# Other half's latent turning placed behind four attention items, idle products in more waits of TensorE, first group's turning one item later

**Profiler page.** The page is one execution under the profiler, slowest core; times in us unless marked ns, Lnnn a source line. Parts: engine busy times, 40 slices in busy tenths (PEclk is TensorE's granted clock), DMA queues, the critical chain, the costliest instruction groups (busy, mean ns, idle before and its releaser), DMA issues.

```text
span 145.2 us, 2306 instructions; the slowest of 8 cores (142.5 to 145.2 us)
## 1 busy us (share of the span) xinstructions
PE 124.5 (86%) x806; PEld 91.7 (63%) x806; DVE 83.3 (57%) x282; ACT 66.5 (46%) x135; POOL 54.3 (37%) x80
## 2 busy tenths in 40 slices
PE   6949988898799769977774999999898868899993
PEld 2525645685589557456363887989696345588663
DVE  0475797697753988599724064121415758566651
ACT  2203350532441515578834298967844158833210
POOL 8452135814000201470914208787772306800000
PEclk9995999999999999999999699999999999999999
DMA  5899899400000000000000000000000000000001
GB/s 101 214 325 333 328 341 263 199 0 0 1 0 5 0 0 2 0 5 0 5 0 0 0 0 0 5 0 0 0 5 0 0 0 0 0 5 2 0 2 36
DMA packets 2382, 7.89 MB, mean 54 GB/s; under 512 B 577, under 2 KB 1394, under 8 KB 1986
## 3 DMA queue, kind: packets, MB, share of 16 engines
q1 hardware_dynamic: 2032, 7.64, 16.7%
q10 hardware_dynamic: 338, 0.10, 0.3%
HBM read 7.61 MB, written 0.13 MB: 53 GB/s over the span
## 4 chain that ended last, share of the span: by engine, by line
PE 41%; DVE 28%; POOL 12%; issue 6%; DMA 5%; ACT 5%; ACTq 1%; DVEq 0%
PE PS L501 4%; PE PS L730 4%; POOL s_gbuf L966 4%; DMA s_ctx_rows<-ctx 4%; DVE s_stat L1123 4%; POOL s_rstd L972 4%; PE PS L585 3%; PE PS L548 3%; PE PS L627 3%; PE PS L596 2%; POOL s_nnk L987 2%; POOL s_gbuf L965 2%; DVE s_mv L1130 2%; PE PS L488 2%; DVE s_X L1227 2%
## 5 line engine op out<-in xcount | busy, mean ns | idle before, releaser
L972 POOL TENSOR_TENSOR s_rstd<-s_ve,s_mhalf 128x2 f32<-128x2 f32 x14 | 9.9, 708 | 41.1 <-DVE s_ve L1133 41.0
L875 ACT ACTIVATE s_pr<-PS,s_shift,s_rnk 128x256 f32<-128x256 f32 x32 | 16.2, 560 | 7.5 <-PE PS L682 7.5
L627 PEld LDWEIGHTS PS<-s_vt,s_pr 128*128 128x128 f32 x128 | 16.7, 200 | 1.8 <-issue 0.9
L627 PE MATMUL PS<-s_vt,s_pr 128*128 128x65 f32 x128 | 17.2, 280 | 0.0
L1109 DVE TENSOR_SCALAR s_gbuf<-s_gbuf 128x512 f16<-128x512 f32 (+1 forms) x9 | 4.1, 459 | 15.9 <-POOL s_gbuf L966 15.9
L444 PE MATMUL PS<-s_idle_src 128*128 128x512 f16 x41 | 11.6, 420 | 1.2 <-DVE s_idle_src L1036 1.2
L813 ACT ACTIVATE s_er<-PS,s_slab 128x256 f32<-128x256 f32 x16 | 7.5, 474 | 10.6 <-PE PS L571 10.6
L1227 DVE SCALAR_TENSOR_TENSOR s_X<-PS,s_comb,s_X 128x128 f32<-128x128 f32 x32 | 9.6, 345 | 4.7 <-PE PS L585 4.5
L987 POOL TENSOR_TENSOR s_nnk<-s_ssk,s_mhalf 128x8 f32<-128x8 f32 x4 | 6.6, 1659 | 11.6 <-DVE s_ssk L1251 11.4
L966 POOL TENSOR_TENSOR s_gbuf<-s_gbuf 128x512 f16<-128x512 f32 (+1 forms) x9 | 9.9, 1103 | 0.8
L898 ACT ACTIVATE s_er<-PS 128x256 f32<-128x256 f32 x17 | 6.5, 384 | 7.6 <-PE PS L435 6.6
(11 more groups left out here) (229 smaller groups left out, 281.2 us busy)
## 6 DMA issues: line engine op xcount, KB each, us to landing
s_gbuf<-slab SPq DMA_DIRECT2D x1, 2176.0 KB, 17.4
s_slab<-slab SPq DMA_DIRECT2D x1, 1360.0 KB, 20.8
s_slab<-slab SPq DMA_DIRECT2D x1, 1024.0 KB, 12.4
s_slab<-slab SPq DMA_DIRECT2D x1, 768.0 KB, 8.1
s_RW<-rows SPq DMA_DIRECT2D x1, 532.0 KB, 6.4
s_slab<-slab SPq DMA_DIRECT2D x1, 516.0 KB, 9.8
s_slab<-slab SPq DMA_DIRECT2D x1, 275.5 KB, 5.7
s_X<-x SPq DMA_DIRECT2D x2, 128.0 KB, 4.3
```

The lines of the kernel that those rows point to most:

```text
L627: last = mm(PV[g][t][:, h % HG * DV:(h % HG + 1) * DV], both(pr[:, n % SLOTS, :], j)[:, tile(t)], vt[:, 2 * kp + j, h, :], start=False, st ...
L875: last = nc.scalar.activation(both(pr[:, k % SLOTS, :], j), both(SIM[SIM_BANK[k]], j), ACT.Exp, bias=shift[:, :], scale=rnk[:, hf, t, hd:h ...
L972: g.tensor_tensor(rstd[:, s, :], ve[:, s, :], mhalf[:, 0:NT], ALU.pow).then_inc(rstd_ready[s], 1)
```

**Old kernel.**

| | us |
|---|---|
| time, median of 3 runs | 147.25 (147.02 to 148.1) |
| profiled execution, its own time | 146.97 |
| its span, slowest core (core 5) | 145.2 |
| spans of the 8 cores | 142.5 to 145.2 |
| busy on core 5: TensorE, VectorE, ScalarE, GpSimd | 124.5, 83.3, 66.5, 54.3 |

**Task.**

```python
x = x + _L0_xattn_ref(_layernorm(x), ctx_1024, ...)      # first layer
x = x + _L0_ffn_ref(_layernorm(x), ...)                  # 8 experts, top 2
x = x + _L1_xattn_ref(ctx_1024, _layernorm(x), mask, ...)
x = x + _L1_ffn_ref(_layernorm(x), ...)                  # 32 experts, top 6, and a shared one

def _L1_xattn_ref(x, latents, mask, ...):
    x, latents = layer_norm(x, ...), layer_norm(latents, ...)
    q = latents @ Wq
    k, v = jnp.split(jnp.concatenate([x, latents], axis=1) @ Wkv, 2, axis=-1)
    q, k, v = map(to_heads, (q, k, v))                   # 8 heads of 64
    q, k = l2norm(q) * q_scale, l2norm(k) * k_scale
    sim = jnp.einsum('bhid,bhjd->bhij', q, k) * 8.0
    attn = softmax(where(full_mask, sim, max_neg))
    out = einsum('bhij,bhjd->bhid', attn, v)
    return layer_norm(out.reshape(b, m, INNER) @ Wo, ln_o_w, ln_o_b)
```

**Modification.** The list `SPINS` gets new counts and five new entries. The steps `set.spin/8` to `set.spin/12` are put into the list. `other.lat_norm` and `other.lat_turn` move behind further attention items. `set.b2_parts` moves ahead. `turn_group(0)` is done at attention step 16 and not 15, by TensorE and ScalarE alike.

```diff
--- before.py
+++ after.py
@@ -98,7 +98,7 @@
 
 EARLY = 8
 BY_WEIGHT = 13
-SPINS = [8, 3, 2, 2, 2, 6, 2, 16]
+SPINS = [8, 3, 6, 2, 2, 6, 2, 20, 4, 2, 2, 3, 2]
 AHEAD = 4
 ROUTE_STEPS = 4
 
@@ -108,21 +108,21 @@
     set.context_kv set.spin/2 own.n1_norm set.query_keys other.x_norm own.n1_turn other.x_turn set.context_v set.ctx_norm
     own.scores own.centre set.ctx_turn own.exp other.fold set.value_out set.ctx_rows1 own.probs other.n1_norm set.value_add
     set.consts set.spin/3 own.probs_turn other.n1_turn set.ctx_vc own.ca other.scores set.ctx_unit own.n2_norm other.centre own.n2_turn
-    set.spin/4 own.lin1 other.exp set.ctx_scaled other.probs set.ctx_halves own.lin2 other.probs_turn own.n3_norm other.ca
-    set.ctx_turn1 set.spin/5 own.y_norm other.n2_norm set.b2_parts set.shift own.y_turn set.spin/6
+    set.spin/4 own.lin1 other.exp set.b2_parts set.ctx_scaled other.probs set.ctx_halves own.lin2 other.probs_turn own.n3_norm other.ca
+    set.ctx_turn1 set.spin/5 own.y_norm other.n2_norm set.shift own.y_turn set.spin/6
     own.gate0 own.hidden/0 other.n2_turn own.hidden/1 own.out/0 own.hidden/2 other.lin1 own.out/1 own.hidden/3
     own.out/2 other.lin2 own.hidden/4 own.out/3 other.n3_norm own.hidden/5 own.out/4 other.y_norm own.hidden/6
-    own.out/5 own.hidden/7 own.out/6 own.out/7 own.moe_back other.y_turn other.gate0 other.hidden/0 other.hidden/1 own.lat_norm
+    own.out/5 own.hidden/7 set.spin/11 own.out/6 set.spin/12 own.out/7 own.moe_back other.y_turn other.gate0 other.hidden/0 other.hidden/1 own.lat_norm
     other.out/0 other.hidden/2 own.lat_turn other.out/1 other.hidden/3 own.q_rows other.out/2 own.k_rows
     other.hidden/4 own.k_high/0 other.out/3 own.k_low/0 own.k_high/1 other.hidden/5 own.q_unit/0 other.out/4 own.q_unit/1
     own.k_low/1 other.hidden/6 own.k_turn/0 other.out/5 own.k_turn/1 own.q_low/0 own.q_low/1 own.k_norm other.hidden/7
     own.q_turn/0 other.out/6 own.q_turn/1 own.v_rows
-    late.attn/0 other.out/7 other.moe_back late.attn/1 other.lat_norm other.lat_turn late.attn/2 set.split/0 late.attn/3
-    other.k_rows other.k_high/0 other.k_low/0 other.k_high/1 late.attn/4 late.attn/5 other.k_norm other.k_low/1
+    set.spin/8 late.attn/0 other.out/7 other.moe_back late.attn/1 late.attn/2 other.lat_norm set.spin/9 late.attn/3
+    other.lat_turn set.split/0 other.k_rows other.k_high/0 other.k_low/0 other.k_high/1 late.attn/4 late.attn/5 other.k_norm other.k_low/1
     other.v_rows late.attn/6 set.split/1 other.k_turn/0 other.k_turn/1 late.attn/7 set.split/2 late.attn/8 late.attn/9
     set.split/3 late.attn/10 late.attn/11 set.split/4 late.attn/12 set.split/5 late.attn/13 set.split/6 late.attn/14
     set.split/7 late.attn/15 set.split/8 late.attn/16 late.attn/17
-    late.wo_first late.attn/18 late.wo set.spin/7 late.no_norm late.z_norm late.z_turn
+    late.wo_first late.attn/18 late.wo set.spin/7 late.no_norm late.z_norm set.spin/10 late.z_turn
     late.route late.pick/0 late.gate_up/0 late.pick/1 late.gate_up/1 late.gate_up/2 late.gate_up/3 late.pick/2
     late.pick/3 late.gate_up/4 late.gate_up/5 late.gate_up/6 late.comb1_turn late.gate_up/7 late.weigh/0
     late.gate_up/8 late.weigh/1 late.down/0 late.gate_up/9 late.weigh/2 late.down/1 late.gate_up/10 late.weigh/3
@@ -437,7 +437,7 @@
             def set_up(name, k=0):
                 if name == "spin":
 
-                    to = {3: bank(0, TR), 5: bank(0, SA), 6: bank(0, SA), 7: bank(1, RS)}.get(k, bank(0, SB_))
+                    to = {3: bank(0, TR), 5: bank(0, SA), 6: bank(0, SA), 7: bank(1, RS), 8: bank(1, SA), 9: bank(1, SA), 10: bank(1, RS), 11: bank(1, SA), 12: bank(1, SA)}.get(k, bank(0, SB_))
                     if k == 0:
                         pe.wait_ge(idle_ready, 1)
                     for _ in range(SPINS[k]):
@@ -681,8 +681,8 @@
                                 mm(dst, kA[:, h, at], qT[:, h, :], start=True, stop=False)
                                 last = mm(dst, kA[:, h, at], qB[:, h, :], start=False, stop=True)
                         last.then_inc(sim_psum, 1)
-                    if k - LAG - 1 in GROUP_END:
-                        turn_group(GROUP_END.index(k - LAG - 1))
+                    if k - LAG - 2 == GROUP_END[0]:
+                        turn_group(0)
                 elif name == "wo_first":
                     pe.wait_ge(slab_in[IN_D], 16)
                     output_product(0)
@@ -875,8 +875,8 @@
                                 last = nc.scalar.activation(both(pr[:, k % SLOTS, :], j), both(SIM[SIM_BANK[k]], j), ACT.Exp,
                                                             bias=shift[:, :], scale=rnk[:, hf, t, hd:hd + 1])
                             last.then_inc(exp_done, 1)
-                    if k - LAG - 1 in GROUP_END:
-                        out_turned(GROUP_END.index(k - LAG - 1))
+                    if k - LAG - 2 == GROUP_END[0]:
+                        out_turned(0)
                 elif name == "wo":
                     out_turned(GROUPS - 1)
                     nc.scalar.activation(warm[:, :], ident[0:1, 0:1], ACT.Sigmoid)
```

**Estimate beforehand.** TensorE carries most of the kernel, and the slowest core sets the time: core 5 summed to 141.7 us, core 1 to 142.5, 2.7 less than 145.2. Taken from 147.25 this gave 144.5 us, range 142.5 to 146.6.

**Outcome.** The kernel now needs 2.6% less time.

| | before | after |
|---|---|---|
| time, median, us | 147.19 (147.02 to 148.1, 4 runs) | 143.66 (143.25 to 144.0, 4 runs) |
| profiled execution, its own time | 146.97 | 144.0 |
| its span, slowest core | 145.2 (core 5) | 142.2 (core 6) |
| spans of the 8 cores | 142.5 to 145.2 | 140.2 to 142.2 |
| TensorE busy on the slowest core | 124.5 | 126.6 |

The ratio of the times is 0.9741, with a 95% interval of 0.970 to 0.978: 2.6% faster. The forecast was 144.5 us, in a range of 142.5 to 146.6.

A forecast was written before the change was run, and what follows sets the result against it.

The forecast's parts named there:

- The clock falls behind waits of TensorE, and that is worth 1.3 us near 80 us.: Core 5 from 80 to 83.5 us: clock at 0.63 behind an idle stretch; full speed does that work 1.3 us sooner.
- The order alone gives 0.7 us, not the whole wait of 2.46 us: Around the latent turning: second score and value items run inside the wait; key rows start perhaps 0.7 us sooner.
- Four more idle products ahead of the query keys save 1.7 us: Behind the context key and value products: they keep the clock up, 0.62 on core 5 from 10 to 14.5 us.
- Six more idle products at the end cost 0.2 us.: At the kernel's end: they take 1.4 us against an idle 1.14 us, so plus 0.2 us.
- The first group's turning saves nothing.: The turning of the first group, moved by the change: no saving counted.
- Core 1, without the early fall, bounds the result at 142.5 us of span.: Slowest core after: core 1 ended at 144.3 with only the later dip; 144.3 - 1.3 - 0.7 + 0.2 = 142.5.

**Why the prediction was right.**

The kernel went from 147.2 to 143.7 us, ratio 0.974 (0.970 to 0.978). **The main cause is the place of the other half's latent turning, and its worth lies mostly in TensorE's clock.** With the turning alone put back into its old place the kernel took 146.4 to 146.5 us. The stretch from the first attention item to the other half's key rows, 10.0 us on six of eight cores before, is 8.0 us on all eight after.

Point by point:

- *The clock falls behind waits of TensorE, and that is worth 1.3 us near 80 us.* Right, and somewhat too small. The prediction took one window of 3.5 us at a granted clock of 0.63, which began after the fall. Cores of the same execution whose clock held did the stretch in 8.4 us, those whose clock fell in 10.0: 1.65 us. The prediction did not say whether order or idle products would hold the clock. It is the order: with no new idle product at all the clock stayed at 1.00 there on all eight cores, and with the idle products but the old place of the turning it fell on seven of eight cores.
- *The order alone gives 0.7 us, not the whole wait of 2.46 us, since ScalarE now takes the fourth item's exponentials first.* Right in kind: a wait of 1.35 us for ScalarE opened behind the turning. The size is 8.4 less 8.0, so 0.4 us.
- *Four more idle products ahead of the query keys save 1.7 us on a core that fell there.* Right that they hold the clock; the size was too large for the core that it was counted on. In the kernel before, core 5 took 1.0 us longer than the cores that did not fall, and core 4 1.6 us. The likely reason is that the sum took the whole window of 4.5 us as work that goes with TensorE's clock, while TensorE was busy for 3.72 us of it. Without new idle products four of eight cores fell there and took 61.6 to 62.1 us to the first attention item, the others 60.4; with these four products as the only new ones none did.
- *Six more idle products at the end cost 0.2 us.* This term missed: they cost nothing, 5.8 us from the last output product to the last turning before and after, as they end just when the rows are ready. What they may save was left out. The clock fell in the routing, at 112 to 122 us, on two cores before, on seven when only the turning was moved and on five when only the early idle products were added. It fell on none in three kernels that have the six: the changed one, the one with the bias split put back and the one without the idle products at the attention items. No run takes the six by themselves. A fall there cost 0.15 to 1.05 us.
- *The first group's turning saves nothing.* This term, put at nothing without a reason, was mis-sized: the stretch from the key rows to the last output product is 28.0 us, was 28.3 on most cores before, and stayed 28.3 where only the latent turning was moved. TensorE's wait of 0.6 us for the first group's rows is gone, and one of 0.4 us for their copy has opened. No run takes this part by itself.
- *Left out of the sum: the split of the second expert bias moved ahead.* With that alone put back TensorE again waited 0.77 us for its transfer, and the way to the first attention item was 60.9 us in place of 60.4 on every core.
- *Core 1, without the early fall, bounds the result at 142.5 us of span.* The reasoning by core was right and gave the size of the whole; the sum for that core was short. Core 1 went from 144.3 to 141.4 us: 1.65 for the clock, 0.4 for the order, 0.5 for the bias and 0.3 for the first group make 2.85 us of 2.9. The forecast had 1.8 of these, and was 0.8 us too high. That it was not further off is in part luck. The slowest core after the change was not core 1 but core 6, at 142.2 us, close to the forecast bound: its key products started at 11.7 us, 1.1 us later than in the execution before, and that hid most of the 1.4 us which it had gained.

The parts do not add, and what each is worth depends on what else is in. Moved alone into the kernel of before, the turning brought only 0.7% (0.3% to 1.1%): the slowest core was then one whose clock fell both in the early wait and in the routing, and the mean granted clock over all cores, 0.981, was that of before. With the bias split and the first group's turning moved as well, and still no new idle product, the mean time fell by a further 1.5 us, from 146.15 to 144.64, at a mean clock of 0.991. The shorter stretches of these two small moves explain 0.8 us of it, and the rest goes with fewer falls of the clock, for which no cause is shown. The new idle products brought 1.0 us more and a clock of 1.00 on every core. Taken out of the changed kernel, where the other falls are gone, the turning's place costs 1.9% (2.8 us).

Open is how much the idle products other than the four early ones are worth: the kernel with only these took 144.1 us, with an interval that meets the changed kernel's. The six at the attention items had no effect that shows: without them it took 144.0 us and every clock stood at 1.00. The five in the first experts were not tried by themselves. Open too is whether idle products inside the 2.46 us wait, with the old order kept, would have held the clock there.

**What to carry to other kernels.**

Look at the granted clock of every core over the same stretch before you price a wait of TensorE: behind a wait of 2.46 us the products of the next few microseconds took nearly twice as long on most cores and not on others, so a wait can cost its own length and 1.65 us more. Fill such a wait with real work that stands next in the order: here that also saved 0.4 us by itself. In the early wait, which no work filled, four idle products kept the clock up. When the time is that of the slowest core, list the disturbances of each core and sum them by core, for with one cured the next can set the time, as it did when only the turning was moved. Take a part out of the finished kernel as well as adding it to the old one before you give it a worth: here the same move was worth 1.9% and 0.7%.

**What the runs showed of the hardware.**

- Equal waits did not have equal effects. In one execution the wait of 2.46 us was the same on all eight cores, and the clock fell behind it on six. The early wait was 1.74 and 1.94 us on the two cores that fell there before; without the new idle products cores fell with 1.37 to 1.94 us of it and one with 1.69 us did not. The Trainium skill, "TensorE: Matmul & The Clock Gate", Part 1, states that the window in which activity is watched runs free of the kernel's start, so that one kernel has a different number of products at the low clock from one execution to the next. That some cores fell behind a wait and others not would fit this, but no run shows where in the window a wait lay.
- Where one fall was gone, others were more frequent. With the turning alone moved, the clock fell in the routing on seven cores and not on two, in one execution of each kernel, and the mean clock over all executions was 0.981 in both. The wait ahead of the last turning had not changed.
- Idle products at the end of a wait cost nothing where they ended when the wait did: 22 of them took 4.91 us, they closed the wait of 1.14 us behind the 16 of before, and the last turning still started 5.8 us behind the last output product.
